# ScalarE normalises x and reads the near part of the turned local weights; early matmuls and new orders in a four-stage transformer layer

### What is the reference?

```python
# x is (8, 512, 256) float32
x = x + local_attention(layernorm(x))    # stage A: 44 offsets: 41 near ones, then 96, 128, 384
x = x + experts(layernorm(x))            # stage F, first time
x = x + causal_attention(layernorm(x))   # stage B
x = x + experts(layernorm(x))            # stage F again (cut in two halves, G and H, for the last batch)

def _layernorm(x, ...):
    mu = x.mean(-1, keepdims=True)
    var = ((x - mu) ** 2).mean(-1, keepdims=True)
    return (x - mu) * rsqrt(var + 1e-5)
```

### What was edited?

- The phase `xn`: VectorE makes one small operation, -mean * rstd for all tiles, and ScalarE then makes `xn` as Identity(rstd * x + bias), one activation per tile. What `xn` must wait for from the attention call before (its turned tiles taken, its split parts written) moves to ScalarE with it, and the moments' writers on VectorE wait in exchange until the call before has its `xn`. The wait of F0's `xn` for the set-up falls away.
- The phase `pB`: the copy of the near part from PSUM moves from VectorE to ScalarE.
- TensorE runs 28 matmuls of ones into bank 7 before it waits for its first input.
- The lists `ORDERS` of all engines are written anew.

```diff
-    p.put("xn", ("DVE", 0.34 * tiles, ("pow", "POOL")))
+    p.put("xn", ("DVE", 0.1, ("pow", "POOL")), ("ACT", 0.37 * tiles))
...
-                p.put(("pB", i, q), ("PE", 0.35, ("read", i, "DMA")), ("DVE", 0.4))
+                p.put(("pB", i, q), ("PE", 0.35, ("read", i, "DMA")), ("ACT", 0.36))
...
 ORDERS = {
     "DVE":
-        "A0.0x2 S0.0 A0.0x2 S0.0 A0.1x17 A1.0 A0.1x6 A1.0 S0.0 A0.1 S0.0 A0.2x2 A0.6 A1.0x2 A0.2 A0.6 A0.2 A0.4x2 "
+        "A0.0x2 S0.0 A0.0x2 S0.0 A0.1x7 A1.0 A0.1x6 A1.0 A0.1x11 S0.0x2 A1.0x2 A0.2x2 A0.6 A0.2 A0.6 A0.2 A0.7 A0.6 "
...
+EARLY = 28
...
-NORM = {"var": 1, "rstd": 1, "xn_ready": TT, "norm_step": 2}
+NORM = {"var": 1, "rstd": 1, "shift_ready": 1, "xn_ready": TT, "norm_step": 2}
...
+            def normalised(u, src, norm):
+                act.wait_ge(*nth(u, "shift_ready", 1))
+                before = attention_before(u) if u in ATTENTION else None
+                if before:
+                    for x in latest(before, [("xnT", k) for k in range(KD)]):
+                        act.wait_ge(*bank_full(before, x))
+                    if before.stage == "B":
+                        act.wait_ge(*nth(before, "split_written", 16 * 2 * len(STACK)))
+                for i in tiles_of(u):
+                    nc.scalar.activation(norm.xn[:, i, :], src[:, i, :], ACT.Identity, scale=norm.rstd[:, i:i + 1],
+                                         bias=norm.mv[:, i, 0:1]).then_inc(sem[u.stage]["xn_ready"], 1)
...
+                elif kind == "pB":
+                    q = name[2]
+                    act.wait_ge(*bank_full(u, name))
+                    ps, read = place(u, name)
+                    nc.scalar.copy(ptB[0:NEAR - 1, 8 * q:8 * q + 8, :],
+                                   ps[0:NEAR - 1, 0:8 * (NEAR - 1)].rearrange("p (h t) -> p h t", h=8)
+                                   ).then_inc(read, 1)
...
-            def normalised(u, src, norm):
+            def shifts(u, norm):
                 dve.wait_ge(*nth(u, "rstd", 1))
...
-                for i in tiles_of(u):
-                    nc.vector.tensor_scalar(norm.xn[:, i, :], src[:, i, :], norm.mv[:, i, 0:1], norm.rstd[:, i:i + 1],
-                                            ALU.subtract, ALU.mult).then_inc(sem[u.stage]["xn_ready"], 1)
+                rows = rows_in(u)
+                nc.vector.scalar_tensor_tensor(
+                    out=norm.mv[:, rows, 0], in0=norm.mv[:, rows, 0], scalar=-1.0, in1=norm.rstd[:, rows],
+                    op0=ALU.mult, op1=ALU.mult).then_inc(sem[u.stage]["shift_ready"], 1)
...
                     for n in range(TT):
                         tile_moments(u, x_, norms["AB"], n)
+                    norm_read(u)
                     moments(u, norms["AB"], EPS)
...
         @block.tensor
         def _(pe):
+            pe.wait_ge(setup_dve, 1)
+            for _ in range(EARLY):
+                nc.tensor.matmul(bank[7][:], ones_b[:], ones_b[:].unsqueeze(1).broadcast_to([P, 4, P]), start=True,
+                                 stop=True)
+
             pe.wait_ge(pack_a_loaded, 16)
```

More of the change, by code:

```diff
@@ L132, in norm_phases @@
     p.put("pow", ("POOL", 1.3, ("stats", "DVE")))
-    p.put("xn", ("DVE", 0.34 * tiles, ("pow", "POOL")))
+    p.put("xn", ("DVE", 0.1, ("pow", "POOL")), ("ACT", 0.37 * tiles))
     for k in range(KD):
-        p.put(("turn", k), ("PE", 0.11 * tiles, ("xn", "DVE")), ("ACT", 0.16 + 0.08 * tiles),
+        p.put(("turn", k), ("PE", 0.11 * tiles, ("xn", "ACT")), ("ACT", 0.16 + 0.08 * tiles),
               ("DVE", 0.1 + 0.14 * tiles))
@@ L170, in local_phases @@
             needs.append(("prod", USED_BY[q], "PE"))
-        p.put(("prod", q), ("DVE", 0.067 * len(runs(q)) + 0.534 * len(of), *needs), ("PE", 0.9 if r < 3 else 1.3 if g == NG - 1 else 1.1))
+        p.put(("prod", q), ("DVE", 0.067 * len(runs(q)) + 0.534 * len(of), *needs), ("PE", 0.87 if r < 3 else 1.3 if g == NG - 1 else 1.1))
         if r == 3:
@@ L197, in local_phases @@
             for q in range(2 if i > 0 else 0):
-                p.put(("pB", i, q), ("PE", 0.35, ("read", i, "DMA")), ("DVE", 0.4))
+                p.put(("pB", i, q), ("PE", 0.35, ("read", i, "DMA")), ("ACT", 0.36))
         elif kind == "oT":
-            needs = [("pA", i, q, "ACT") for q in range(4)] + [("pB", i, q, "DVE") for q in range(2 if i > 0 else 0)]
+            needs = [("pA", i, q, "ACT") for q in range(4)] + [("pB", i, q, "ACT") for q in range(2 if i > 0 else 0)]
             if i >= 2:
@@ L302, in expert_phases @@
             if n == 5:
-                p.put("ln_b", ("DVE", us(1.25, 0.1), ("xn", "DVE")))
+                p.put("ln_b", ("DVE", us(1.25, 0.1), ("xn", "ACT")))
         elif kind == "gT":
@@ L371 @@
     "DVE":
[30 rows of a table removed]
-    "POOL":
[67 rows of a table removed]
-    "ACT":
[39 rows of a table removed]
[28 rows of a table added]
+    "POOL":
[4 rows of a table added]
+    "ACT":
[102 rows of a table added]
 }
@@ L526, in between_calls @@
                 needs.append(([f for f in at[:n] if f.stage == "F"][-1], "close", "DVE"))
-        if n == 0 and first == ("xn", "DVE"):
-            needs.append((SETUP, "rounded", "ACT"))
+        if n == 0 and first == ("xn", "ACT"):
+            needs.append((SETUP, "ready", "ACT"))
         if n == 0 and first == (("turn", 0), "PE"):
@@ L561, in between_calls @@
     if first == ("stats", "DVE"):
-        needs.append((prev, "xn", "DVE"))
-    if first == ("xn", "DVE"):
+        needs.append((prev, "xn", "ACT"))
+    if first == ("xn", "ACT"):
         needs.append((prev, ("turn", 1), "PE"))
@@ L621, in fills_of @@
         return [("oT", g)] if k == 0 else [], (("oT", g), "ACT")
-    if kind in ("qk", "pA", "mT", "oT", "oNT"):
+    if kind in ("qk", "pA", "pB", "mT", "oT", "oNT"):
         return [phase], "DVE" if stage == "B" and kind == "qk" else "ACT"
@@ L1259, in local_attention @@
             def local_attention(u, name):
-                kind, i = name[0:2]
-                if kind == "turn":
+                kind, i = name[0:2] if isinstance(name, tuple) else (name, 0)
+                if kind == "xn":
+                    normalised(u, x_home(u), norms["AB"])
+                elif kind == "turn":
                     read_xnT(u, norms["AB"], i)
@@ L1303, in causal_attention @@
             def causal_attention(u, name):
-                kind, n = name[0:2]
-                if kind == "turn":
+                kind, n = name[0:2] if isinstance(name, tuple) else (name, 0)
+                if kind == "xn":
+                    normalised(u, x_home(u), norms["AB"])
+                elif kind == "turn":
                     read_xnT(u, norms["AB"], n)
@@ L1352, in experts @@
                 w, dd = cols.stop - cols.start, dd_of(u)
-                if kind == "turn":
+                if kind == "xn":
+                    normalised(u, x_home(u), norm_of(u))
+                elif kind == "turn":
                     read_xnT(u, norm_of(u), n)
@@ L1475, in counted, with norm_read @@
                     assert step[u, which] == SIGNALS[u.stage][which], (u, which, step[u, which])
+            def norm_read(u):
+                before = attention_before(u)
+                if before:
+                    dve.wait_ge(*nth(before, "xn_ready", TT))
             def tile_moments(u, src, norm, i, which=""):
@@ L1498, in read_rest @@
                                         ALU.subtract).then_inc(read, 1)
-            def normalised(u, src, norm):
+            def shifts(u, norm):
                 dve.wait_ge(*nth(u, "rstd", 1))
-                before = attention_before(u) if u in ATTENTION else None
-                if before:
-                    for x in latest(before, [("xnT", k) for k in range(KD)]):
-                        dve.wait_ge(*bank_full(before, x))
-                    if before.stage == "B":
-                        dve.wait_ge(*nth(before, "split_written", 16 * 2 * len(STACK)))
-                if u is EXPERT_CALLS[0]:
-                    dve.wait_ge(setup_act, ACT_SETUP)
-                for i in tiles_of(u):
-                    nc.vector.tensor_scalar(norm.xn[:, i, :], src[:, i, :], norm.mv[:, i, 0:1], norm.rstd[:, i:i + 1],
-                                            ALU.subtract, ALU.mult).then_inc(sem[u.stage]["xn_ready"], 1)
+                rows = rows_in(u)
+                nc.vector.scalar_tensor_tensor(
+                    out=norm.mv[:, rows, 0], in0=norm.mv[:, rows, 0], scalar=-1.0, in1=norm.rstd[:, rows],
+                    op0=ALU.mult, op1=ALU.mult).then_inc(sem[u.stage]["shift_ready"], 1)
             def softmax_local(u, i):
@@ L1551, in local_attention @@
                         tile_moments(u, x_, norms["AB"], n)
+                    norm_read(u)
                     moments(u, norms["AB"], EPS)
                 elif kind == "xn":
-                    normalised(u, x_, norms["AB"])
+                    shifts(u, norms["AB"])
                 elif kind == "turn":
@@ L1581, in local_attention @@
```

(9 more changed lines are left out.)

### What does the profiler show before the change?

One profiled execution on the slowest core, in us unless ns is written; L12 is line 12 of the kernel. 1 busy time (PEld: TensorE's weight loads), 2 busy tenths in 40 slices (PEclk: granted clock), 3 DMA queues, 4 the chain that ended last, 5 costly groups with the idle time before them and its releaser, 6 DMA issues.

```text
span 1647.1 us, 29575 instructions
## 1 busy us (share of the span) xinstructions
PE 1531.2 (93%) x11156; PEld 936.3 (57%) x11171; DVE 1261.9 (77%) x3077; ACT 805.7 (49%) x1546; POOL 142.1 (9%) x160
## 2 busy tenths in 40 slices
PE   5689999999899989999899999999999999898988
PEld 2274575456654567554765557555565556556556
DVE  7959866997679866898677986879785996854834
ACT  4043545527355454545446273553536455364555
POOL 1010110000101020010200002000110101000000
PEclk9899999999999999999999999999999999899999
DMA  9140360004500163002710046000540015304000
GB/s 328 31 168 14 113 212 1 5 13 176 172 2 17 40 229 81 4 1 79 242 44 2 16 147 202 2 17 1 217 131 3 15 56 191 91 2 135 22 2 27
DMA packets 50715, 133.93 MB, mean 81 GB/s; under 512 B 6320, under 2 KB 22640, under 8 KB 46096
## 3 DMA queue, kind: packets, MB, share of 16 engines
q1 hardware_dynamic: 50576, 132.03, 24.6%
HBM read 80.86 MB, written 46.04 MB: 77 GB/s over the span
## 4 chain that ended last, share of the span: by engine, by line
PE 64%; DVE 24%; DMA 4%; issue 3%; ACT 2%; POOL 2%; SPq 0%; DVEq 0%; POOLq 0%; ACTq 0%
PE bank L1806 25%; DVE arena_AB L1573 11%; PE bank L2082 6%; PE bank L1895 6%; PE bank L2095 6%; PE bank L1967 3%; PE bank L1915 3%; PE bank L2002 3%; PE bank L1979 3%; DVE bank L1624 2%; PE bank L1832 2%; DMA arena_AB<-band 2%; POOL rstd_F L1190 1%; PE bank L1935 1%; DVE stats_F L1478 1%
## 5 line engine op out<-in xcount | busy, mean ns | idle before, releaser
L1573 DVE TENSOR_TENSOR arena_AB<-qT,kT 128x2048 f32<-128x2048 f32 (+3 forms) x240 | 398.2, 1714 | 6.6 <-ACT kT L1267 3.9
L1624 DVE CUSTOM_DVE_ANT_0 bank<-bank,causal_b 128x512 f32<-128x512 f32 (+3 forms) x512 | 234.4, 522 | 49.0 <-PE bank L1967 48.2
L1895 PE MATMUL bank<-arena_AB,slot_w 128*32 128x512 f32 x1408 | 194.0, 614 | 21.6 <-DVE arena_AB L1573 21.3
L1339 ACT ACTIVATE arena_AB<-bank 128x512 f32<-128x512 f32 (+1 forms) x352 | 170.2, 577 | 78.3 <-PE bank L1983 78.0
L1374 ACT ACTIVATE arena_F<-bank,kept 128x512 f32<-128x512 f32 (+1 forms) x256 | 155.4, 680 | 26.2 <-PE bank L1806 25.1
L2095 PE MATMUL bank<-kept,arena_F 128*128 128x256 f32 x512 | 121.3, 382 | 1.8 <-issue 0.9
L1806 PE MATMUL bank<-cont_hi,by_cont 128*128 128x512 f32 (+3 forms) x289 | 122.0, 426 | 1.0 <-DVE cont_lo L1704 0.9
L1806 PE MATMUL bank<-arena_F,kept 128*128 128x512 f32 (+1 forms) x272 | 119.2, 576 | 2.1 <-DVE arena_F L1723 1.9
L1190 POOL TENSOR_TENSOR rstd_F<-var_eps_F,minus_half 128x4 f32<-128x4 f32 (+1 forms) x34 | 43.8, 1287 | 885.9 <-DVE var_eps_F L1489 885.9
L2082 PE MATMUL bank<-arena_F,kept 128*64 128x512 f32 (+1 forms) x512 | 116.3, 587 | 0.4 <-ACT arena_F L1374 0.2
L1806 PE MATMUL bank<-cont_lo,by_cont 128*128 128x512 f32 (+3 forms) x289 | 109.2, 381 | 0.0
(11 more groups left out here) (243 smaller groups left out, 2723.0 us busy)
## 6 DMA issues: line engine op xcount, KB each, us to landing
arena_AB<-band SPq DMA_DIRECT2D x32, 1344.0 KB, 7.4
arena_AB<-stacks SPq DMA_DIRECT2D x64, 384.0 KB
stacks<-qT SPq DMA_DIRECT2D x48, 256.0 KB, 2.9
band<-arena_AB SPq DMA_DIRECT2D x32, 328.0 KB, 4.2
stacks<-xnT SPq DMA_DIRECT2D x32, 256.0 KB, 2.6
band<-kT SPq DMA_DIRECT2D x4, 1352.0 KB, 20.2
stacks<-xn SPq DMA_DIRECT2D x16, 256.0 KB, 3.2
v<-V SPq DMA_DIRECT2D x8, 306.0 KB
```

The source lines that it names most:

```text
L1339: nc.scalar.activation(p_T[n % RS][:, cols[0]:cols[-1] + 1, 0:w], ps[:, 0:len(cols) * w].rearrange("p (c q) -> p c q", c=len(cols)), ACT.E ...
L1573: ins = nc.vector.tensor_tensor(prod[SET_AT[i]][:, col:col + c, :], qT[:, hf, :].unsqueeze(1).broadcast_to([P, c, T]), k, ALU.mult)
L1624: ins = nc.vector.tensor_tensor_reduce(out=s, in0=s, in1=causal[:, (TT - 1 - i) * P:T], scale=-1.0, scalar=BIG, op0=ALU.add, op1=ALU.min, ...
L1895: ins = nc.tensor.matmul(ps[HS * col:HS * (col + 1), :], slot_w[:, slot(n), :], prod[SET_AT[i]][:, col, :], start=r == 0, stop=False, skip ...
```

### What were the times without the change?

| | |
|---|---|
| median time | 1649.36 us |
| the profiled execution's own time | 1649.2 us |
| its span | 1647.1 us |
| mean granted TensorE clock | 0.981 |
| TensorE matmul busy | 1531.2 us (93%) |
| VectorE busy | 1261.9 us (77%) |
| ScalarE busy | 805.7 us (49%) |
| GpSimd busy | 142.1 us (9%) |

### Faster or slower?

The kernel needs nearly the same time, 0.27% less.

The changed kernel took 1644.29 us (median of 20 runs, 1640.28 to 1649.62) against 1649.14 us for the kernel before (20 runs, 1644.37 to 1652.78). The ratio is 0.9973, with a 95% interval of 0.9963 to 0.9982: 4.85 us less, by the medians.

A forecast was written before the change was run, and what follows sets the result against it. TensorE was taken to bound all but the first 80 us or so, where VectorE does. Terms of +0.2 - 1.6 - 1.5 - 5 = -7.9 us were rounded down to -6 us, giving 1643 us, range 1633 to 1655.

The forecast's parts named there:

- the largest term of the sum, 5 us of closed waits: From 120 us on, a quarter of TensorE's waits for VectorE's normalising (11.7 us) and near copies (8.3 us) closes: -5 us.
- TensorE bounds nearly all of the span: After about 80 us TensorE bounds, so VectorE's removed work returns only the time for which TensorE waits for it.
- some 75 us: VectorE time of the work moved away: 128 normalising operations of 406 ns and 48 copies of 473 ns.
- Four normalising operations of ScalarE cost about what VectorE's cost: At the start, four ScalarE operations near 383 ns, a hand-over and the bias against four of 406 ns: +0.2 us.
- The strongest way to the other side: ScalarE's four operations precede PSUM reads TensorE awaits; 0.3 us lost at each of 32 calls, 1655 us; slower 0.21.
- The new orders count as nothing: The rewritten order lists of all engines were given no gain or loss, as the rows showed no direction.
- The second call's normalising leaves the stretch that VectorE bounds: The second attention call's four operations, first at 67.9 us, leave the stretch up to about 80 us: -1.6 us.
- The early matmuls give 1.5 us: At the start, early matmuls mend TensorE's slow first passes, shortening the eight turns and first projections: -1.5 us.

### Why was the prediction right in its sum and wrong in its largest step?

The forecast was 1643 us, from 1649.4; it came to 1644.29 us, 0.9973 of the time before (0.9963 to 0.9982). The direction and the size hold, and the time lies in the range. The reasoning does not: the largest term of the sum, 5 us of closed waits, did not come about, so that the sum agrees partly by luck.

**The main cause of the gain is the move of the near copies to ScalarE.** With that move alone in the kernel before, nothing else changed, it took 1643.6 us against 1648.5 (ratio 0.9976). With that move alone undone in the changed kernel, it took 1650.0 us, 5.7 us more and even with before. TensorE's waits for these 48 copies fell from 8.9 to 3.3 us in the first case and rose from 3.8 to 8.8 us in the second. The copies came sooner mainly by their place in the list: at the longest wait VectorE played 2.3 us of other blocks after the near part had been turned (TensorE waited 2.65 us), where ScalarE copied at once (0.39 us). Of 24 pairs of copies four came 2.3 to 2.7 us after their turn before, and one with the copies alone moved. The rest of the change comes to about nothing: without the early matmuls the changed kernel took 1646.7 us, some 3 us more than with the near copies alone moved, and the early matmuls give 2.4 of that back.

- *TensorE bounds nearly all of the span, and so the 57 us taken from VectorE are not worth their length.* Right. TensorE's busy share stayed at 93% while VectorE's fell from 77% to 73%. The "some 75 us" were too many: VectorE lost 57.5 us, since neighbouring operations overlap (four of 406 ns took 1.38 us together) and the small bias operation was added.
- *TensorE's 20 us of waits for normalising and near copies close by a quarter, 5 us.* This is the step that failed. It counted both waits alike, and together they did not close: from 120 us on they were 20.0 us before and 24.0 us after. The near copies' waits closed by more than half (8.3 to 3.2 us). Those for the normalised x rose from 11.7 to 20.8 us. The idle time of an engine is put down to the last releaser: it says that a result came late, not that another engine would bring it sooner.
- *Four normalising operations of ScalarE cost about what VectorE's cost, +0.2 us at the start.* Mis-sized. I took 383 ns from ScalarE's read of a bank, which has no operands of scale and bias; the operation itself took 587 to 598 ns (the medians for the different tiles) and four of them 2.07 us, against 1.39 us on VectorE. With xn on ScalarE and no early matmuls TensorE's first turn began at 11.46 us, against 9.76 before, 0.2 us of it a later input: +1.5 us where +0.2 was forecast. The longer operations are 0.7 us of that. Most of the other 0.8 us is ScalarE's own list: the bias was ready at 8.5 us, but ScalarE was rounding the first weights from 7.75 us on, for 1.47 us, and began xn at 9.13 us. The Trainium skill, "ScalarE: Activation LUTs", section "What ACT_TABLE_LOAD costs", has 186 ns + 0.833 ns per element, about 93 ns for each pointer operand, and an overlap of about 93 ns between neighbours; for 256 elements with both a scale and a bias pointer an estimate from these figures is 585 ns. By that rule, the trace agrees: 587 to 598 ns each, and (2.07 - 0.59) / 3 = 0.49 us from start to start.
- *The strongest way to the other side: ScalarE, in order, puts four operations ahead of what TensorE waits for, 0.3 us at each of 32 calls, 1655 us.* The loss is real and larger, and it comes by another way. With xn alone moved, in the old order, the kernel took 1667.8 us against 1648.5: 19.2 us over 32 calls, 0.6 us at each. TensorE's waits for all other results of ScalarE hardly grew (18.0 to 20.3 us). It waited for the normalised x itself, 24 times instead of 11 and 43.0 instead of 23.4 us, as that came later: where no other work stood between, TensorE's turns began 2.37 us after GpSimd's power instead of 1.47.
- *The new orders count as nothing.* That holds for the sum, but not for the parts. With both moves and the old order the kernel took 1661.9 us; with both moves and the new order, still without early matmuls, 1646.7. That is 15.2 us for the lists, given these moves. TensorE's waits for the normalised x were 42.3 us in the first and 32.6 in the second, so some 10 of the 15 us are seen there. With the old engines the new lists lost 6.7 us (1655.8 against 1649.1). So they are worth something only together with the moves, and what they repair is mostly the loss from moving xn. In both of these mixed kernels the moved blocks stood in lists not written for them, which may be part of the figures.
- *The second call's normalising leaves the stretch that VectorE bounds, -1.6 us.* Right in kind: from VectorE's first product to the end of its set-up work before the softmax the changed kernel needs 1.2 us less (19.46 to 79.96 us, against 18.71 to 80.44).
- *The early matmuls give 1.5 us.* Borne out by the rows: the first eight turns took 1.07 us with them and 1.94 without, and VectorE's first product began 1.6 us sooner. Taking them out cost 2.4 us by the medians (1646.7 against 1644.3; by the means 2.5, with a 95% interval of about 0.6 to 4.4).

What stays open is how the gain divides between waits and clock. In the two profiled executions TensorE's idle time from its first turn on did not fall (106.1 us before, 110.6 after); it was its busy time without the early matmuls that fell, from 1531.2 to 1521.7 us. Part of that is time at the lower of TensorE's two clock levels, 1.2 GHz: 2 x (1 - mean clock) x span is 63 us before and 56 us after, of which at most half is lost. Single runs of one kernel differ by as much (the changed kernel ranged from a mean clock of 0.979 at 1649.2 us to 0.986 at 1640.7), but the averages differ too: 0.9805 over the 40 runs of the kernel before that were made beside the experiments, 0.9824 over the 20 of the changed one. By these, up to 3.3 us of the 4.2 us between the mean times are clock (3.3 with a 95% interval of about 1.6 to 5.0). With the near copies alone moved it is up to 4.1 of 4.6 us, but with them put back in the changed kernel only 1.4 of 5.1 us. One link is seen in the trace: behind the wait of 2.65 us for a near copy, which ended at 999.4 us, the mean granted clock was 0.57 from 1000 to 1004 us, and with the near copies on ScalarE it stayed at 1.00 there.

```profile
996.00:1000.00 4.00, 1.34 (x30) 1.06 (x31) 3.86 (x11) 0.21 (x1) 0.00 (x0) 1.00 0.71 233
1000.00:1004.00 4.00, 4.00 (x66) 3.52 (x59) 0.64 (x2) 1.74 (x4) 1.97 (x3) 0.57 1.01 356
```

```profile
989.00:993.00 4.00, 3.61 (x82) 3.15 (x83) 3.62 (x11) 2.04 (x5) 0.18 (x1) 1.00 0.77 242
```

But the clock does not follow the near copies alone. With the new lists and the old engines its mean was 0.9830, and the kernel was 6.7 us slower. That the move of the near copies makes the gain rests on the medians, both ways; the share of the clock in it is not shown. How the new lists win back the other 5 of their 15 us stays open as well.

### What carries over to other kernels?

A wait of the bounding engine for a result shows what is late, not that another engine would be sooner: before an operation is moved, put its duration in the same form, with its pointer operands, on the new engine beside the old one, and look at what stands ahead of it in both engines' lists when its input is ready. Here the near copy gained mainly by its place, and the normalising lost by its length and its place. When a change bundles two moves and a new order, run each move alone in the old order first, and check each term of a forecast even where the sum came out. One of them alone gave 1643.6 us, the other alone 1667.8, and the bundle 1644.3.

### What did the runs show of the hardware?

- An identity of 128x256 float32 from memory on ScalarE with both scale and bias as one value per partition took 587 to 598 ns, a tanh of the same size out of a bank, without them, 383 ns; VectorE's subtract and multiply with two such values took 406 ns.
- The near copy, 40x320 out of a bank, took 429 ns on ScalarE against 473 ns on VectorE. It is the shorter of the two on its new engine and the one that gained, but 44 ns for each of 48 copies are 2.1 us in all, less than the 5.6 us by which the waits fell.

```profile
L1310 ACT COPY arena_AB<-bank x48: 416/429/442, 100.5 to 1390.8; 40x320 f32<-40x320 f32 x48
```

- 28 matmuls of ones from 1.23 us on, with no result used, halved the time of the eight turns behind them (1.94 to 1.07 us), though TensorE stood idle for 1.05 us in between. The projections after the next pause, of 1.68 us, ran slowly again: their first two took 1.19 us together both with and without the early matmuls, and the granted clock for 10 to 20 us was 0.83, where it had been 1.00 in the kernel before. So the second of these idle stretches, or the level that the chip then granted, took part of it back. The Trainium skill, "TensorE: Matmul & The Clock Gate", section "What's actually happening", says that the slow state is the default and that activity releases it. The turns agree, 421 ns each in the execution whose TensorE had done nothing, and 272 ns each behind the matmuls of ones. The granted clock does not show this first slow time: in the kernel before it reads 1.00 for 10 to 20 us, though the turns there took 421 ns.
